# A cross-attention and two expert layers on one core: the attention written out anew with second buffers, and the first expert product turned

**Trace summary.** One profiled execution on the slowest core, in us unless ns is written; L12 is line 12 of the kernel. 1 busy time (PEld: TensorE's weight loads), 2 busy tenths in 40 slices (PEclk: granted clock), 3 DMA queues, 4 the chain that ended last, 5 costly groups with the idle time before them and its releaser, 6 DMA issues.

```text
span 642.6 us, 13877 instructions
## 1 busy us (share of the span) xinstructions
PE 483.5 (75%) x3583; PEld 345.4 (54%) x3584; DVE 412.0 (64%) x1438; ACT 305.7 (48%) x1106; POOL 186.9 (29%) x270
## 2 busy tenths in 40 slices
PE   0366887888878874229999999993739573999997
PEld 0133563555645554115555555551229572999996
DVE  3653968778788785565666666664947625665662
ACT  0163866867778584213444444442366222544552
POOL 2000003342624525653555555562023000000000
PEclk9978987998989886558999999997559655999999
DMA  7991110101202101121222222213400000000001
GB/s 216 294 336 44 50 51 18 67 28 55 83 12 70 33 1 35 44 74 52 66 66 66 66 66 66 66 50 119 160 0 2 2 0 0 19 16 21 28 16 34
DMA packets 38910, 39.95 MB, mean 62 GB/s; under 512 B 5728, under 2 KB 31456, under 8 KB 38752
## 3 DMA queue, kind: packets, MB, share of 16 engines
q1 hardware_dynamic: 34528, 30.61, 15.8%
q0 software_dynamic: 4352, 8.99, 4.1%
HBM read 27.98 MB, written 11.61 MB: 62 GB/s over the span
## 4 chain that ended last, share of the span: by engine, by line
PE 43%; DVE 6%; issue 4%; POOL 3%; ACT 2%; DMA 2%; DVEq 0%; SPq 0%; POOLq 0%; ACTq 0%
PE pb L488 13%; PE pb L616 5%; PE upper L632 4%; PE upper L502 4%; PE upper L641 3%; PE pb L605 2%; POOL sent_rows L941 2%; PE upper L495 2%; PE pb L579 2%; PE pb L550 2%; PE pb L298 1%; PE pb L476 1%; PE pb L624 1%; PE upper L564 1%; PE upper L565 1%
## 5 line engine op out<-in xcount | busy, mean ns | idle before, releaser
L690 ACT ACTIVATE P<-pb,nm 128x128 f32<-128x128 f32 x256 | 90.9, 411 | 25.1 <-DVE nm L1103 25.1
L488 PE MATMUL pb<-W12T,xtT 128*128 x144 | 83.3, 661 | 10.4 <-DVE gl L1417 8.0
L970 POOL DMA_INDIRECT done_rows<-yt,row_to x72 | 70.8, 983 | 35.0 <-issue 35.0
L941 POOL DMA_INDIRECT sent_rows<-xr_out,slot_now x64 | 63.0, 984 | 20.7 <-issue 20.6
L799 ACT ACTIVATE sig<-pb 128x256 f32<-128x256 f32 x72 | 27.6, 383 | 87.0 <-PE pb L488 87.0
L690 ACT ACTIVATION_READ_ACCUMULATOR P<-pb,nm 128x1 f32 x256 | 64.6, 252 | 0.0
L1415 DVE TENSOR_TENSOR gl<-sig,pb 128x256 f32<-128x256 f32 x72 | 30.3, 421 | 52.6 <-ACT sig L799 52.6
L1100 DVE TENSOR_REDUCE mx<-pb 128x4 f32<-128x512 f32 x64 | 41.1, 684 | 18.8 <-PE pb L354 18.6
L502 PE MATMUL upper<-W3T,glT 128*128 x288 | 44.1, 276 | 0.1
L319 PE MATMUL upper<-ctxT,WkT 128*128 128x512 f32 x32 | 23.5, 876 | 27.4 <-DVE lift L1046 23.5
L502 PEld LDWEIGHTS upper<-W3T,glT 128*128 128x128 f32 x288 | 37.9, 191 | 0.3 <-issue 0.3
(11 more groups left out here) (242 smaller groups left out, 1152.4 us busy)
## 6 DMA issues: line engine op xcount, KB each, us to landing
xt<-sent_rows SPq DMA_DIRECT2D x72, 65.0 KB
ctxT<-in_ctxT SPq DMA_DIRECT2D x8, 512.0 KB, 3.5
ctx<-in_ctx SPq DMA_DIRECT2D x1, 4096.0 KB, 20.9
Kq<-done_rows SPq DMA_DIRECT2D x8, 512.0 KB, 4.0
mask_rows<-in_mask_rows SPq DMA_DIRECT2D x8, 256.0 KB, 3.6
W12T<-in_W12T SPq DMA_DIRECT2D x1, 2048.0 KB, 8.2
out<-xs SPq DMA_DIRECT2D x8, 256.0 KB, 2.3
done_rows<-yt,row_to POOLq DMA_INDIRECT x72
```

The lines of the kernel that those rows point to most:

```text
L488: mm(flat[2 + at % 2], xtT[:, at % 2, :], W12T[:, ds(e, 1), :, :].rearrange("p a m h -> p (a m h)"), start=True, stop=True).then_inc(Z["h_ ...
L690: last = do(P[:, b % 2, h, :], pb[2 * (b % 2) + h // 4][:, h % 4, :], ACT.Exp, bias=nm[:, b % 2, h:h + 1], scale=HEAD_DIM ** -0.5, accum_o ...
L941: pool.indirect_dma_start(sent_rows, bass.IndirectOffsetOnAxis(ap=slot_now[:, k * GB + b:k * GB + b + 1], axis=0), xr_out[:, k, b, :], Non ...
L970: pool.indirect_dma_start(done_rows, bass.IndirectOffsetOnAxis(ap=row_to[:, at:at + 1], axis=0), yt[:, at % RING, :], None).then_inc(Z[f"y ...
```

**Timings so far.**

| | before |
|---|---|
| median of 3 runs | 644.47 us (642.88 to 646.62) |
| profiled execution, its own time | 644.58 us |
| span of its trace | 642.6 us |
| TensorE matmul busy | 483.5 us, 75% |
| VectorE busy | 412.0 us, 64% |
| ScalarE busy | 305.7 us, 48% |
| GpSimd busy | 186.9 us, 29% |
| sends of the routed rows (line 941) | 64, mean 984 ns |
| ScalarE copy of 128x512 within SBUF (line 744) | mean 710 ns |
| ScalarE square of 128x256 (line 740) | mean 417 ns |

**Reference program.**

```python
def _L0_xattn_ref(src, tgt, src_mask, tgt_mask, W_src, b_src, W_tgt, b_tgt, W_out, b_out):
    src_trans = (einsum('bsf,of->bso', src, W_src) + b_src) * src_mask[:, :, None]
    tgt_trans = (einsum('btf,of->bto', tgt, W_tgt) + b_tgt) * tgt_mask[:, :, None]
    src_key, src_val = split(src_trans, 2, axis=2)          # 8 heads of 16
    scores = einsum('bthd,bshd->bhts', q, k) / sqrt(16)
    attn = softmax(where(src_mask == 0, -inf, scores), axis=-1)
    tgt_update = einsum('bhts,bshd->bthd', attn, v)
    return einsum('btf,of->bto', concatenate([tgt, tgt_update], 2), W_out) + b_out

def _L0_ffn_ref(x, Wg, W1, W2, W3):                        # 8 experts, 2 per token
    top_v, top_i = top_k(einsum('bsd,ed->bse', x, Wg), 2)
    probs = softmax(top_v, axis=-1)
    for e in range(8):
        w_e = sum(probs * (top_i == e), axis=-1)
        h1, h2 = x @ W1[e].T, x @ W2[e].T
        out = out + ((h1 * sigmoid(h1) * h2) @ W3[e].T) * w_e[..., None]
    return out

x = x + _L0_xattn_ref(ctx, _layernorm(x), mask, mask, ...)
x = x + _L0_ffn_ref(_layernorm(x), ...)
x = x + _L1_xattn_ref(_layernorm(x), ctx, ...)   # needs rsqrt(mean(ctx * ctx)) of every context row
x = x + _L1_ffn_ref(_layernorm(x), ...)
```

**Patch.**

- The attention is written out anew on all engines in another order of the same steps. The context columns (ctxT), the rows to send (xr_out), their slots (slot_now) and the transposed tokens (lnT, lnTo, in turn) each have two buffers, so the wait for a group's sends and the copy of lnT to lnTo fall away. TensorE takes the places and the routed transposes later in a group. The choice of experts of a group is one group later on VectorE.
- The normalized tokens are made by ScalarE (with a bias of -mean * rstd), and not by VectorE. The row maxima of a sequence are one reduction of 128x1024 with the sign turned, and not two of 128x512 and a small product; the factor 1/4 of the scores goes into the keys.
- The squares of the context leave the attention: ScalarE makes all 32 between the attention and the tile loop. The product of the context with g_init goes from GpSimd in the attention to VectorE in the tile loop, in every second tile; the square root of the means comes after that loop.
- The first product of a tile is turned: the expert's weights are the stationary side in four blocks of 128 columns, copied by ScalarE into a fixed place two tiles ahead (W_now), and the tile's transposed rows stream. The hidden units then lie on the partitions, and the two transposes of the gated rows and their copy out of PSUM (glT) fall away. The second product follows one step earlier, at tile i-1.

In the diff the old lines of VectorE's attention are left out (they stand in the kernel above).

```diff
+        flat_V = over(V[:, :, :, :], "p b h d -> p (b h d)")
+        marked = 2 * GB * WIDE
+        xr_outs = (xr_out[:, :, :, :], over(flat_V[:, GB * HEADS * 48:GB * HEADS * 48 + marked], "p (k b d) -> p k b d", k=2, b=GB))
+        ctxTs = (ctxT[:, :, :], over(flat_V[:, 3072:4096], "p (c n) -> p c n", c=2))
...
+        W_now = P[:, :, 0:4, :]
...
+            load_mask(1)
+            with sp.Fori(2, NG - 1, 2) as g:
+                load_ctx(g, 0); load_mask(g)
+                load_ctx(g + 1, 1); load_mask(g + 1)
...
-            def values(g):
-                pe.wait_ge(Z["q_sb"], g + 1)
-                pe.wait_ge(Z["shares_sb"], g)
+            def values(g, half):
                 for b in range(GB):
...
-                turn_probs(g, 0); scores(g, 2); attend(g, 0); turn_probs(g, 1)
+            def attention(g, half, following, q, p):
+                turn_probs(g, 0)
+                scores(g, 3)
+                attend(g, 0)
+                turn_probs(g, 1)
+                if following:
+                    keys(g + 1, 1 - half)
+                attend(g, 1)
+                turn_probs(g, 2)
+                if following:
+                    tokens_T(g + 1)
+                attend(g, 2)
+                if following:
+                    queries(g + 1, 1 - half)
+                turn_probs(g, 3)
+                if following:
+                    pe.wait_ge(Z["q_sb"], g + 2)
                 if p is not None:
-                    pe.wait_ge(Z["v_sb"], g + 1)
                     places(p)
-                scores(g, 3)
+                if following:
+                    scores(g + 1, 0)
+                attend(g, 3)
                 if p is not None:
                     pe.wait_ge(Z["place_done"], p + 1)
-                if following:
-                    keys(g + 1)
-                attend(g, 1)
-                if following:
-                    tokens_T(g + 1)
-                turn_probs(g, 2)
-                if following:
-                    queries(g + 1)
-                attend(g, 2)
+                shares_T(g)
+                if following:
+                    scores(g + 1, 1)
+                pe.wait_ge(Z["shares_sb"], g + 1)
                 if q is not None:
-                    if following:
-                        pe.wait_ge(Z["q_sb"], g + 2)
                     routed_T(q)
-                turn_probs(g, 3)
+                if q is not None and not following:
+                    gates(q)
+                project(g, half)
+                if q is not None and following:
+                    gates(q)
+                if following:
+                    scores(g + 1, 2)
                 if q is not None:
-                    gates(q)
                     pe.wait_ge(Z["gate_sb"], q + 1)
-                elif following:
-                    pe.wait_ge(Z["q_sb"], g + 2)
-                attend(g, 3)
-                shares_T(g)
-                if following:
-                    scores(g + 1, 0); scores(g + 1, 1)
-                    values(g + 1)
-                project(g)
-            keys(0); tokens_T(0); queries(0); values(0); scores(0, 0); scores(0, 1)
-            attention(0, True, None, None)
-            attention(1, True, 0, None)
-            with pe.Fori(2, NG - 1) as g:
-                attention(g, True, g - 1, g - 2)
-            attention(NG - 1, False, NG - 2, NG - 3)
+                if following:
+                    values(g + 1, 1 - half)
+            keys(0, 0); tokens_T(0); queries(0, 0)
+            pe.wait_ge(Z["q_sb"], 1)
+            values(0, 0)
+            scores(0, 0); scores(0, 1); scores(0, 2)
+            attention(0, 0, True, None, None)
+            attention(1, 1, True, 0, None)
+            attention(2, 0, True, 1, 0)
+            with pe.Fori(3, NG - 2, 2) as g:
+                attention(g, 1, True, g - 1, g - 2)
+                attention(g + 1, 0, True, g, g - 1)
...
-            def hidden(i, at, e):
+            def hidden(i, at):
                 pe.wait_ge(Z["xtT_sb"], i + 1)
+                pe.wait_ge(Z["w_now"], i + 1)
                 pe.wait_ge(Z["g_done"], i - 1 if not isinstance(i, int) else max(i - 1, 0))
-                mm(flat[2 + at % 2], xtT[:, at % 2, :], W12T[:, ds(e, 1), :, :].rearrange("p a m h -> p (a m h)"),
-                   start=True, stop=True).then_inc(Z["h_ps"], 1)
-            def turn_gated(i, at):
+                for c in range(4):
+                    last = mm(pb[2 + at % 2][:, c, :], W_now[:, at % 2, c, :], xtT[:, at % 2, :], start=True, stop=True)
+                last.then_inc(Z["h_ps"], 1)
+            def outward(i, at, e):
                 pe.wait_ge(Z["g_done"], i + 1)
-                pe.wait_ge(Z["glT_sb"], i - 1 if not isinstance(i, int) else max(i - 1, 0))
-                for c in range(2):
-                    last = tr(pb[4 + at % 2][:, c, :], gl[:, at % 2, c * 128:(c + 1) * 128], ident[:])
-                last.then_inc(Z["glT_ps"], 1)
-            def outward(i, at, e):
-                pe.wait_ge(Z["glT_sb"], i + 1)
                 pe.wait_ge(Z["yt_done"], i - 1 if not isinstance(i, int) else max(i - 1, 0))
                 for c in range(2):
-                    last = mm(pb[6 + at % 2][:, 0, :], glT[:, at % 2, c, :], W3T[:, ds(e, 1), c, :].rearrange("p a d -> p (a d)"),
+                    last = mm(pb[6 + at % 2][:, 0, :], gl[:, at % 2, c * 128:(c + 1) * 128], W3T[:, ds(e, 1), c, :].rearrange("p a d -> p (a d)"),
                               start=(c == 0), stop=(c == 1))
                 last.then_inc(Z["y_ps"], 1)
...
-            def tile_step(i, at, e, e_before):
+            def tile_step(i, at, e_before):
                 if not isinstance(i, int) or i < TILES:
-                    hidden(i, at % RING, e)
+                    hidden(i, at % RING)
                 if not isinstance(i, int) or i + 1 < TILES:
                     turn_tile(i + 1, (at + 1) % RING)
-                if not isinstance(i, int) or 1 <= i <= TILES:
-                    turn_gated(i - 1, (at - 1) % RING)
-                if not isinstance(i, int) or 2 <= i:
-                    outward(i - 2, (at - 2) % RING, e_before)
+                if not isinstance(i, int) or 1 <= i:
+                    outward(i - 1, (at - 1) % RING, e_before)
...
+            def tokens(g):
+                act.wait_ge(Z["lnT_ps"], g)
+                for b in range(GB):
+                    n = ds(g * GB + b, 1)
+                    do(xn[:, b, :], xs[:, n, :].rearrange("p a d -> p (a d)"), ACT.Identity, bias=shift1[:, n], scale=rstd[:, n]).then_inc(Z["xn_done"], 1)
...
+            def square(n):
+                act.wait_ge(Z["sq_done"], n)
+                do(sq[:], ctx[:, ds(n, 1), :].rearrange("p a f -> p (a f)"), ACT.Square, accum_out=ctx_ss[:, ds(n, 1)]).then_inc(Z["sq_done"], 1)
+            def attention(g, half, following, q, p):
+                probs_T(g, 0)
                 exps(g, 2)
+                probs_T(g, 1)
                 if q is not None:
                     route_norm(q)
+                exps(g, 3, range(4))
+                if following:
+                    keys(g + 1)
+                exps(g, 3, range(4, 6))
+                probs_T(g, 2)
+                if following:
+                    normed_T(g + 1, 1 - half)
+                exps(g, 3, range(6, HEADS))
                 if p is not None:
                     odds_of(p)
-                probs_T(g, 1)
-                if following:
-                    keys(g + 1)
-                    act.wait_ge(Z["lnTo_sb"], g + 1)
-                    normed_T(g + 1, 0, 7)
-                probs_T(g, 2); exps(g, 3)
                 if q is not None:
-                    routed_T(q)
+                    stage(q, 1 - half)
                 probs_T(g, 3)
-                if c is not None:
-                    squares(c)
                 act.wait_ge(Z["shares_ps"], g + 1)
                 act.wait_ge(Z["upd_sb"], g)
                 do(shares[:], flat[7], ACT.Copy).then_inc(Z["shares_sb"], 1)
                 if following:
-                    exps(g + 1, 0); exps(g + 1, 1, range(4))
-                    probs_T(g + 1, 0)
-                    exps(g + 1, 1, range(4, HEADS))
+                    exps(g + 1, 0, range(4))
                 if q is not None:
-                    stage(q)
+                    routed_T(q)
+                if following:
+                    exps(g + 1, 0, range(4, HEADS))
+                    exps(g + 1, 1)
+            act.wait_ge(Z["shift1_done"], 1)
+            tokens(0)
+            act.wait_ge(Z["bk_done"], 1)
             keys(0)
-            normed_T(0, 0, 7)
-            exps(0, 0); exps(0, 1, range(4))
-            probs_T(0, 0)
-            exps(0, 1, range(4, HEADS))
-            attention(0, True, None, None)
-            attention(1, True, 0, 0)
-            with act.Fori(2, NG - 1) as g:
-                attention(g, True, g - 1, g - 1, g - 2)
-            attention(NG - 1, False, NG - 2, NG - 2, NG - 3)
-            odds_of(NG - 2)
```

(161 more changed lines are left out.)

268 lines of the change are left out of this document (97 added, 171 removed).

**Outcome.** Run time went down by 2.5%.

The changed kernel took 629.05 us (median of 4 runs, 627.91 to 629.27) beside 645.22 us of the kernel before (4 runs, 642.88 to 646.62): ratio 0.9749, 95% interval 0.9716 to 0.9782, 16 us less. The forecast was 612 us, 32 us less. The profiled execution took 629.09 us, its span is 627.3 us.

The account below looks back on a forecast made before the run. The prediction took attention as shared by three engines, none full, and the tile loop as set by TensorE. Attention 18 us, tiles 17 and zero between made 35 off 644.5: 610, stated as 612 us, range 594 to 632.

Parts of the forecast that it names:

- both of its terms: Attention: 18 us less over eight groups; tile loop: 17 us less over 72 tiles; 35 us off 644.5.
- TensorE's waits for the counts and the routed rows: Attention: TensorE's waits of 10.2 and 7.4 us in five groups go behind other work; 2.3 us gained per group.
- Some of the waits will come back in another place: Attention: the reason for taking 2.3 us and not the full 3.5 us of waits per group.
- VectorE is relieved: Attention: VectorE loses the tokens and a small product per sequence; no size of its own, within the 18 us.
- A tile would take 1.76 us and not 2.0: Tile loop: TensorE sets the 2.0 us tile; without two transposes and a chain step it takes 1.76, 17 us over 72.
- the 0.25 us of the forecast: Tile loop: two overlapped transposes of 0.27 us each leave TensorE's stream, perhaps 0.25 us a tile.
- The weight loads would hide in part only: Tile loop: the six added loads of weights per tile hide behind the streaming only in part; no separate size.
- Nothing gained or lost between attention and tiles: Between attention and tiles: 16 us of squares on ScalarE hide behind sends, late choice adds 2 to 3; counted zero.

**Why the direction was right and the size was wrong.**

The main cause of the outcome: after three groups in which it gained, the new order of the attention ran into a wait of its own. With the groups (0 to 7, of four sequences each) divided at the update of x, it was 14.3 us ahead at the end of group 2, some 2 of them only by where that mark lies, and 9.7 us at the end of the attention; the shorter tile loop added 5.6 us. In group 2, which has all of the router's steps and none of GpSimd's additions beside them, TensorE waited 2.1 us for VectorE to copy the transposed probabilities of the third sequence out of PSUM. From group 3 on that copy stood behind the router's steps and also behind a stop of 1.8 us that GpSimd's addition of the output bias causes, TensorE waited 4 us, and groups 3 to 6 took 26.1 us beside 26.4 before and the last one 28.0 beside 22.3. With that copy moved ahead the kernel took 0.957 of the time of the kernel before, with the additions left out 0.959, with both 0.947, where the changed kernel took 0.975: 11, 11 and 18 us less than that (615.8, 615.0 and 608.4 us, on other chips than the 629.05).

The forecast was 32 us less, 612 us with a range of 594 to 632; 16 us came. The 629 us lie in the range, near its slow end, but the gain was half of the forecast one, and both of its terms were too large.

1. *TensorE's waits for the counts and the routed rows, 3.5 us a group, would go and some come back elsewhere; 2.3 us a group, 18 in all.* The waits went: 10.2 and 7.4 us in five groups became none. The gain didn't follow: 9.7 us at the end of the attention. The step that failed is the overlap: that behind the two waits nothing else was late, but for 1.2 us. In groups 3 to 6 a wait of 3.9 us in the mean for the copy (3.98 in group 6) took their place, more than the 3.5 that had gone, and a group gained 0.3 us. The granted clock was 0.66 in the 5 us behind it, and over groups 3 to 6 it was 0.87, 0.87, 0.93 and 0.93, where it had been 1.00, 0.94, 0.94 and 0.94. "Some of the waits will come back in another place" was said, and not looked for: the new order of VectorE puts 22 operations between the copy for the second sequence and that for the third, and the diff shows their steps. Groups 1 and 2 gained 4.7 and 5.1 us, twice the forecast, but not by that step alone: with the router's old place on TensorE put back they lost 2.5 and 0.5 us of it. TensorE was busy 2.6 and 2.4 us less in them, at a granted clock of 1.00 and 0.93 beside 0.93 and 0.88. That the attention still gave 9.7 of the 18 us comes from groups 0 to 2, in part from steps that the forecast had not priced; so far it was luck.

2. *VectorE is relieved.* It is, from 21.2 to 20.7 us busy in group 6, but of that 1.8 us is a stop. In each of the groups 3 to 7 one small operation took 1.7 to 1.8 us more than elsewhere (a comparison of 128x32 took 2.02 us in group 6 and 0.19 in group 2) and ended with GpSimd's addition of 1.28 us. Without the additions VectorE was busy 18.9 us a group. Taking the same additions and GpSimd's product of the context out of the old kernel left its groups 3 to 6 at 26.5 us (26.4 with them); there they ran beside reads of PSUM (groups 1, 2 and 7 were 2.3, 2.5 and 1.7 us shorter in that trace). So in the steady groups the cost was made by the new order and not by the operations. The Trainium skill, "SBUF — State Buffer", section "SBUF: two separate sides", says that VectorE and GpSimd share one pair of ports by an exclusive lock: of an operation of VectorE with two SBUF inputs and one of GpSimd that reads SBUF, the one that starts first has the pair and the other is blocked. The trace agrees in part for the groups 3, 5, 6 and 7: the operation that stops has two SBUF inputs and ends within 0.1 us of the addition, but by the records it is VectorE's that starts first, by 0.6 to 0.7 us. In group 4 it was a scaling of 128x4 with one SBUF input, 1.89 us beside 0.15; for such the section names a mode with two ports, and no trace here shows whether it ran in it. That the additions cause the stops is shown by leaving them out; by which way is not.

3. *A tile would take 1.76 us and not 2.0, as TensorE's stream sets it; 17 us.* The change took 5.6 us off the loop (146.0 beside 151.6), and the old loop put back into the changed kernel took 151.3. TensorE's stream did set the tiles of before (busy for 139.5 of 151.6 us), and it fell to 1.6 us a tile, the 0.25 us of the forecast. The step that failed is the tile that this was taken from. The 2.0 us is a mean of seven tiles of 1.85 to 1.93 and one of 2.9 at the turn of the loop, which stayed (2.92 to 3.00). Between the turns the 1.76 us was near what was measured, 1.80, but a tile had less than 0.1 us to give, and not 0.24. And the next bound was sought in busy times: GpSimd's 1.65 us, TensorE's 1.6. It was a chain: first product 1.19 us, the start of ScalarE's sigmoid to that of the copy xtT (the next tile's transposed rows) 0.28, the copy and the handoff 0.33, together 1.80, as ScalarE's program has the copy that TensorE needs next behind the sigmoid. The trace of before already had it: from the start of the first product to that of the copy 1.44 us, and 0.33 more make 1.77. With sigmoid and copy exchanged the loop took 141.1 us. (GpSimd's 1.65 us: from scatter to scatter 1.80 less 0.15 idle. TensorE's 1.6: 0.99 for the first product, 0.11 for the transpose, 0.50 for the second product.)

4. *The weight loads would hide in part only.* From the start of the first product to that of the transpose behind it the eight short matmuls took 0.99 us, the two long ones 0.96. So the loads hid all but 0.03 us, and were no bound.

5. *Nothing gained or lost between attention and tiles.* Right: 34.3 us beside 35.1, with 13.5 us more of ScalarE's work in it (20.8 beside 7.4). GpSimd's sends set this stretch in both.

6. The last group, 5.7 us longer, was in no term. It holds 165 matmuls and not 140, among them 16 for its values (2.05 us), which the old order made ahead of the update of x that divides the groups and the new one behind it. Without the additions it took 21.4 us for the same matmuls, 6.6 less: the stop is 1.8 of these, and 4.8 us is TensorE's busy time, at a granted clock of 1.00 and not of 0.77.

Not settled: which of the new steps gained the 14.3 us of groups 0 to 2. Of the 4.6 us of group 0 some 2 are only the values of the next group, which now stand behind the update of x. It isn't the early load of the context columns, since with it put back the group ended 0.6 us later, which is within what that end differs from trace to trace. Both kernels wait there for a load until 50.7 and 52.1 us, and the new order has less left behind the wait: TensorE is busy 9.7 us to the end of the group and not 15.5. Of the 4.7 us of group 1, the router's old place on TensorE gave back 2.5, of the 5.1 of group 2 only 0.5. The second buffers, the merged row maxima and the tokens on ScalarE were not tried alone.

**What to carry to other kernels.**

When a change takes a wait away in a loop whose engines are each 70 to 80% busy, write down for the new order what stands ahead of every step that another engine needs next; here a copy out of PSUM of 0.7 us that came 4 us late, in part for a stop on its own engine, cost nearly the whole gain of a steady group. Look at where a GpSimd operation falls beside VectorE in the new order, not at how long it is. And take a loop's bound from the time from tile to tile and the chain of one tile, not from a mean that holds the turn of the loop, nor from busy times.

**What the runs showed of the hardware.**

- A small operation of VectorE (128x32, two SBUF inputs, 0.19 us alone) took 2.02 us when it met a GpSimd addition of 1.28 us, so more than the addition itself; two reductions from PSUM of together 1.28 us were not longer beside a GpSimd product of 1.27 us.
- Swapping which operand of a product is held cost 0.03 us in TensorE's stream: eight matmuls of 128 columns with eight weight loads of 0.19 us held TensorE for 0.99 us, two of 512 columns for 0.96 us.
- After 4 us without work TensorE's granted clock was 0.66 over the next 5 us. Of two groups with the same matmuls one at 0.93 took 24.1 us and one at 1.00 22.4; a last group at 0.77 kept TensorE busy for 20.6 us and at 1.00 for 15.8.
